# Layer norm in a four-layer attention and FFN kernel: the reciprocal root from the bits of the variance, on VectorE

## The edit

The square root on ScalarE (line 828), its two semaphores and the reciprocal on VectorE (line 1115) go. VectorE shifts the bits of the variance right by one as an unsigned integer, takes them from the constant 0x5F3759DF, reads the result as a float, and makes three Newton steps where there was one. What ScalarE's helper did beside the square root, the gather steps that have to come before a front, stays at its place in the order.

```diff
-            def deviation(f):
+            def rows_before(f):
                 if f is None:
                     return
                 kind, layer, c = phases[fronts[f]]
...
                 if kind == "ffn1" and c >= 3:
                     gather_steps(gather.rest(c - 3))
-                eng.wait_ge(fr_var, f + 1)
-                act(stdev[:, :], vare[:, :], ACT.Sqrt).then_inc(fr_std, 1)
...
-                ts(vare[:, :], mv[:, :, 1], EPS, None, ALU.add).then_inc(fr_var, 1)
-                eng.wait_ge(fr_std, f + 1)
-                own.link(eng.reciprocal(rstd[:, :], stdev[:, :]))
-
-                own.link(tt(newton[:, :], rstd[:, :], rstd[:, :], ALU.mult))
-                own.link(stt(newton[:, :], newton[:, :], -0.5, vare[:, :], ALU.mult, ALU.mult))
-                own.link(stt(rstd[:, :], newton[:, :], 1.5, rstd[:, :], ALU.add, ALU.mult))
+                own.link(ts(vare[:, :], mv[:, :, 1], EPS, None, ALU.add))
+                own.link(ts(halved[:, :], vare[:, :].bitcast(U32), 1, None, ALU.logical_shift_right))
+                own.link(ts(rstd[:, :].bitcast(U32), halved[:, :], -1.0, float(0x5F3759DF), ALU.mult, ALU.add))
+                for _ in range(3):
+                    own.link(tt(newton[:, :], rstd[:, :], rstd[:, :], ALU.mult))
+                    own.link(stt(newton[:, :], newton[:, :], -0.5, vare[:, :], ALU.mult, ALU.mult))
+                    own.link(stt(rstd[:, :], newton[:, :], 1.5, rstd[:, :], ALU.add, ALU.mult))
```

More of the change, by code:

```diff
@@ L146, in build @@
         mv = sb("mv", [P, TI, 2])
-        vare, stdev, newton, rstd = (sb(s, [P, TI]) for s in ("vare", "stdev", "newton", "rstd"))
+        vare, newton, rstd = (sb(s, [P, TI]) for s in ("vare", "newton", "rstd"))
+        halved = sb("halved", [P, TI], U32)
         AC, AN = columns(ATTN_PACK)
@@ L211, in build @@
         ld_late = sem("ld_late")
-        fr_var, fr_std, fr_xn, fr_tp, fr_ev = (sem(s) for s in ("fr_var", "fr_std", "fr_xn", "fr_tp", "fr_ev"))
+        fr_xn, fr_tp, fr_ev = (sem(s) for s in ("fr_xn", "fr_tp", "fr_ev"))
         kv_k, kv_kt, kv_v, kv_z, kv_m, kv_p, kv_wr, kv_rd = (
@@ L832, in kv @@
                 if n == 0:
-                    deviation(0)
+                    rows_before(0)
                 eng.wait_ge(kv_k, layer + 1)
@@ L852, in attn @@
                 if not is_tail(n):
-                    deviation(next_front(n))
+                    rows_before(next_front(n))
                 before = gather.take(STEPS[f"attn{layer or 1}"][1])
```

## What the kernel has to compute

```python
def _layernorm(x, axis=-1, eps=1e-05):
    m = jnp.mean(x, axis=axis, keepdims=True)
    v = jnp.var(x, axis=axis, keepdims=True)
    return (x - m) / jnp.sqrt(v + eps)
```

## Baseline

| | |
|---|---|
| median of three runs | 2024.53 us |
| profiled execution, span | 2025.4 us |
| busy: TensorE matmul | 1400.9 us, 69%, 5070 instructions |
| busy: VectorE | 1255.7 us, 62%, 4181 instructions |
| busy: ScalarE | 415.0 us, 20%, 711 instructions |
| busy: GpSimd | 533.8 us, 26%, 560 instructions |
| chain that ended last, by engine | PE 39%, DVE 26%, DMA 17%, POOL 7%, issue 5%, ACT 3% |

### Profiler output for the unedited kernel

How to read it: one execution, slowest core, us unless ns; L and a number is a source line. 1 busy time by engine, 2 the same in 40 slices (tenths; PEclk the granted TensorE clock), 3 DMA queues, 4 the chain that set the end, 5 groups by cost and what they waited for, 6 DMA issues and landing times.

```text
span 2025.4 us, 16984 instructions
## 1 busy us (share of the span) xinstructions
PE 1400.9 (69%) x5070; PEld 728.6 (36%) x5070; DVE 1255.7 (62%) x4181; ACT 415.0 (20%) x711; POOL 533.8 (26%) x560
## 2 busy tenths in 40 slices
PE   4566689976736556465627657837737788898998
PEld 2233346543312323222313233323414354344544
DVE  3445533433858878886887888878877244321675
ACT  1323341113113122131204203212210411100110
POOL 1000000000057246254426745753740000011000
PEclk8777789988958867786857877867877899999999
DMA  6433300250198468558686996996863102120000
GB/s 137 116 37 53 52 26 1 29 92 12 31 188 185 90 147 193 102 140 194 133 192 174 193 166 154 191 187 120 195 138 52 44 0 68 34 66 27 11 11 21
DMA packets 101196, 202.63 MB, mean 100 GB/s; under 512 B 27568, under 2 KB 65328, under 8 KB 99952
## 3 DMA queue, kind: packets, MB, share of 16 engines
q0 software_dynamic: 40960, 134.25, 29.8%
q1 hardware_dynamic: 60144, 67.30, 17.9%
HBM read 185.58 MB, written 15.73 MB: 99 GB/s over the span
## 4 chain that ended last, share of the span: by engine, by line
PE 39%; DVE 26%; DMA 17%; POOL 7%; issue 5%; ACT 3%; SPq 1%; ACTq 0%; DVEq 0%
DMA bufB<-scr_queries 8%; POOL ring L1539 7%; DVE m L1199 5%; PE psum L693 4%; DMA ring<-in_table,rowid 3%; PE psum L752 3%; DVE x_sb L1048 3%; PE psum L597 3%; PE psum L763 3%; DMA scr_queries<-bufB 2%; PE psum L523 2%; DVE ring L1043 2%; PE psum L634 2%; PE psum L606 2%; PE psum L663 2%
## 5 line engine op out<-in xcount | busy, mean ns | idle before, releaser
L1539 POOL DMA_INDIRECT ring<-in_table,rowid x512 | 508.9, 994 | 764.5 <-DVE prob L1332 329.7
L495 PE MATMUL psum<-bufB 112*128 112x154 bf16 x768 | 109.5, 316 | 224.9 <-DMA bufB<-scr_queries 184.2
L1048 DVE SCALAR_TENSOR_TENSOR x_sb<-ring,ew,x_sb 128x256 f32<-128x256 f32 x512 | 246.5, 481 | 5.0
L1043 DVE CUSTOM_DVE_ANT_0 ring<-xg,ring 128x256 f32<-128x256 f32 x512 | 212.8, 416 | 13.8 <-DMA ring<-in_table,rowid 13.8
L495 PEld LDWEIGHTS psum<-bufB 112*128 112x128 bf16 x768 | 78.6, 132 | 257.3 <-issue 191.0
L1525 POOL TENSOR_TENSOR x_sb<-x_sb,wattn 128x256 f32<-128x256 f32 x32 | 22.0, 721 | 539.8 <-ACTq L276 286.9
L1199 DVE TENSOR_REDUCE m<-psum 128x6 f32<-128x924 f32 x96 | 103.0, 1115 | 86.9 <-PE psum L495 82.0
L663 PE MATMUL psum<-xt,wf 128*128 128x512 f32 x320 | 148.4, 619 | 10.2 <-DVE bufA L1354 9.0
L1127 DVE TENSOR_TENSOR x_sb<-x_sb,psum 128x256 f32<-128x256 f32 x128 | 50.3, 418 | 125.4 <-PE psum L606 45.6
L817 ACT ACTIVATE thalf<-dots 128x4 f32<-128x4 f32 x128 | 26.2, 205 | 452.8 <-DVE dots L1043 452.1
L693 PE MATMUL psum<-wf,xt 128*128 128x512 f32 x256 | 114.3, 603 | 1.1 <-DVE x_sb L1425 1.0
(11 more groups left out here) (225 smaller groups left out, 2252.8 us busy)
## 6 DMA issues: line engine op xcount, KB each, us to landing
bufB<-scr_queries SPq DMA_DIRECT2D x84, 256.0 KB, 10.0
scr_queries<-bufB SPq DMA_DIRECT2D x12, 768.0 KB, 3.7
ring<-in_table,rowid POOLq DMA_INDIRECT x512, 5.8
wf<-in_ffn SPq DMA_DIRECT2D x1, 3848.0 KB, 21.9
wattn<-in_attn SPq DMA_DIRECT2D x3, 1282.0 KB, 7.6
bufB<-scr_keys SPq DMA_DIRECT2D x42, 80.0 KB, 5.2
ring<-in_ffn SPq DMA_DIRECT2D x1, 2696.5 KB, 22.2
bufA<-scr_roll SPq DMA_DIRECT2D x4, 592.0 KB
```

Source lines behind the costliest of these rows:

```text
L495: ins = mm(psum[:, pair + z, at:at + S], queries[0:MROW, h, i * P:(i + 1) * P], keys(b)[0:MROW, h, 0:S], start=True, stop=True)
L1043: return eng.tensor_tensor_reduce(row, xg[c % 3][:, i, :], row, 1.0, 0.0, ALU.mult, ALU.add, dots[:, g % 4, j:j + 1])
L1048: return stt(x, ring[:, GRP * (g % (RING // GRP)) + j, D:2 * D], ew[:, g % 4, j:j + 1], x, ALU.mult, ALU.add)
L1539: eng.indirect_dma_start(ring[:, s * GRP + j, :], None, io["table"], bass.IndirectOffsetOnAxis(ap=rowid[c % 3][:, at + j:at + j + 1], axis ...
```

## Measured

Change in run time: +0.84%.

The kernel after took 2043.37 us (median of five runs, 2040.52 to 2046.45) against 2024.53 us before (five runs, 2021.17 to 2032.82). The ratio is 1.0084 with a 95% interval of 1.0062 to 1.0107: slower by 0.8%. In a second comparison, beside the kernel before, it was 1.0074 (1.0057 to 1.0091). The median lies at the very end of the stated range (0.37 us above it), the increase of 12.5 to 21.7 us is two to three times the forecast 6.5 us, and slower by over 0.5% had been given a chance of 0.32, within 0.5% one of 0.51.

A forecast was written before the change was run, and what follows sets the result against it. It took GpSimd's gather to set the pace for a good part of layers 1 and 2, and four fronts to lie on the chain from 1600 us on; 6 + 4 - 3 = +7 us on 2024.5 gave 2031 us, range 2017 to 2043 us.

The forecast's parts named there:

- The chain takes 2.40 us and a front with a hidden table load gets 1.16 us longer.: At each front, twelve linked VectorE instructions 0.20 us apart replace five; where the load was hidden, 1.16 us are added.
- One with an exposed load gets 0.1 us shorter.: At fronts with the 1.28 us table load exposed, as at 1955 us, the old sequence took 2.52 us; 0.1 us is saved.
- VectorE's own streams grow by 24 us.: Over all 32 fronts, 1.16 us each less 13 us of exposed loads: 24 us more, only part setting the end.
- Layer 0 costs nothing, layers 1 and 2 cost 6 us, for half of their fronts are hidden, and 3 us come back from reloads.: Layer 0's nine fronts lie beside transfers or TensorE; 14 later fronts, half counted, add 6 us; lost reloads give 3 us back.
- The reloads of Exp and Tanh behind the square root held up gather steps, 3 us.: On ScalarE, two reloads on the chain each hold up a gather step's tanh; losing them was counted as 3 us saved.
- From 1600 us on, four fronts on the chain add 4.6 us and two give a little back: 4 us.: From 1600 us on, four fronts on the chain add 4.6 us, two with exposed loads return 0.2 us: about 4 us.
- The strongest way to the other side: Ten reloads of 1.28 us delay gather steps while the gather hides layers 1 and 2's longer fronts: -9 us, 2015 us.

## Afterwards

### Why the prediction was right in direction and too small in size

A front, in what follows, is the layer norm of one chunk of 512 rows with its transpose; there are 32, nine of them in layer 0, 14 in layers 1 and 2 before 1600 us, and nine in the last fifth of the time. q3 (queries), out3 (output) and ffn3 (FFN) are phases of the fourth layer.

The forecast was 2031 us, 6.5 us more than before; measured was 2043.4 us, and 0.74 to 0.84% (15 to 17 us) more in two comparisons. **The main cause is the length of the linked VectorE chain: twelve instructions 0.20 us apart in place of five and a wait of 0.27 us. It is paid in the serial last fifth of the kernel, where the other engines wait for it, and there a lower granted TensorE clock comes on top: 12.9 us in all.** With the square root put back in the nine fronts of that part alone the ratio to the kernel before fell to 1.0015, and that part took 425.5 us, as before (426.2 us), where the kernel after needs 439.1 us. With one Newton step in place of three, six links less, and no square root anywhere, that part took 427.9 us and the whole kernel 0.42% less than before.

- *The chain takes 2.40 us and a front with a hidden table load gets 1.16 us longer.* Right: 2.38 us and 1.14 us at the front near 1600 us. *One with an exposed load gets 0.1 us shorter.* Right within 0.1 us: the chains of the last two fronts got 0.22 us shorter each.
- *VectorE's own streams grow by 24 us.* Right: the chains from the last aggregate to the normalising instruction sum to 59.8 us before and 85.4 us after, 25.6 us more.
- *Layer 0 costs nothing, layers 1 and 2 cost 6 us, for half of their fronts are hidden, and 3 us come back from reloads.* The sum of 3 us agrees with the runs: with the new form in the first 23 fronts alone the kernel was 0.15% slower (interval 0.02 to 0.28%, 0.4 to 5.7 us). But one of its terms is wrong, the next one, so the agreement is in part luck. That layer 0 costs nothing was not measured by itself. Nor do the runs give one price for the chain here: 18.3 us more of it cost 3 to 4 us, while with one Newton step 8.6 us less of it went with about 10 us less time; why is open.
- *The reloads of Exp and Tanh behind the square root held up gather steps, 3 us.* Wrong. With all 23 square root loads and their reloads put back on ScalarE, and nothing waiting for the root, the kernel took no longer than without them (1.0046 against 1.0074 of before). The chain of waits before shows three such reloads (at 1103, 1271 and 1442 us), not two. A piece of the chain says what came last, and not what would come last without it; that other things came nearly together with these reloads is the likely reason, not one that was looked at. ScalarE's wait for the variance, which the change also took away, was not put back, so its worth is open. The Trainium skill, page "ScalarE: Activation LUTs", section "What ACT_TABLE_LOAD costs", has about 1283 ns for the load and about 1380 ns more for a drain at every switch to a different table set. The load is 1283 ns here too; but where the load was exposed in the kernel before, it began at 1955.18 us and the square root at 1956.48 us, 1.30 us later, so the drain is not paid on top of it here.
- *From 1600 us on, four fronts on the chain add 4.6 us and two give a little back: 4 us.* This is the step that failed; the stretch grew by 12.9 us. The chains of the four fronts that were counted got 1.05 to 1.15 us longer each, as forecast. Three more did not lie on the chain of waits of before, and the time grew at them all the same. Two of them, in q3 phases at 1686 and 1735 us, had run beside other work that ended almost together with them: 3.7 us of TensorE's matmuls with ScalarE behind them at the one, a trip of two transfers through HBM of 12.3 us at the other. With 1.05 us more they came last themselves. The chain of waits shows the swap at the second (start us, us, what), before:

```profile
1734.78 2.65 DMA scr_corr<-ring
...
1738.22 8.87 DMA ring<-scr_corr
...
1747.22 3.59 PE psum L741 x8
```

and after, where the transfers are no longer in it:

```profile
1744.86 1.42 DVE stats L1107 x4
...
1750.54 0.67 PE psum L444 x4
...
1752.46 5.19 PE psum L733 x8
...
1759.10 3.62 PE psum L742 x8
```

  The third is the front in the last output phase (out3), at 1833 us, where GpSimd adds the bias to the same rows. There TensorE waits for a transfer and not for the front, and it waited longer, 6.23 in place of 4.57 us (before, then after):

```profile
1837.35 5.10 PE L763 MATMUL psum<-bufA,bufB 128*128 128x512 f32 x6 [4.57 <-DMA bufA<-scr_roll]
```

```profile
1850.92 3.73 PE L764 MATMUL psum<-bufA,bufB 128*128 128x512 f32 x4 [6.23 <-DMA bufA<-scr_roll]
```

  In all five profiles that have the new form with three steps there, its first matmul came 5.1 to 5.6 us behind the start of the front, against 4.2 us with one step and 3.9 and 3.2 us with the square root. The transfer was issued 6.6 to 6.7 us ahead of the front in every one of them; why it lands later beside the longer chain is open. So length brings about 6.5 us by six fronts, and the last two give back 0.4 us. The time from this front to the next grew by 1.15 us, which goes with the transfer and is not shown to be the chain's.
- *Not in the sum at all: the clock.* Behind the longer waits the granted TensorE clock shows the half level (1.2 of 2.4 GHz) for longer: 46.6 us in the last stretch against 27.3 us before. Part of that falls on matmuls that everything waits for. With TensorE kept busy by transposes of the identity while it waited for the four q3 fronts, the part from the first of these to the first ffn3 front took 189.5 us; it is 193.1 us without them, and was 186.0 us before. The added transposes left 3.4 us at the half level in that part, where the kernel after has 17.1 us and the kernel before 6.8 us, so their 3.6 us are more than the change had cost there: 7.1 us less 4.3 us for the four chains leave 2.8 us for the clock. The 6.1 us of the eight chains (6.5 less 0.4), the 1.15 us with the transfer and these 2.8 us make 10 of the 12.9 us. Nearly all of the rest lies in two places where the same matmuls took longer beside more time at the half level: behind the attention front near 1605 us (13.7 against 10.2 us of it), and in the last phases (a span of 3.4 us at 2005 us). The two places before, then after:

```profile
1609.87 36.26 PE L663 MATMUL psum<-xt,wf 128*128 128x512 f32 x80
...
1990.64 7.11 PE L693 MATMUL psum<-wf,xt 128*128 128x512 f32 x16
```

```profile
1613.81 37.13 PE L664 MATMUL psum<-xt,wf 128*128 128x512 f32 x80
...
2004.57 8.81 PE L694 MATMUL psum<-wf,xt 128*128 128x512 f32 x16
```

  These 0.9 and 1.7 us are read from the trace. That the longer waits brought them was not tested, and for the second it is in doubt: with one Newton step, where the chains are shorter than before, the same 16 matmuls took 8.47 us.

The strongest way to the other side, that up to ten reloads delayed gather steps, was refuted by the run that put the loads back, as was the term of 3 us.

### What to carry to other kernels

Moving a small function from another engine to a string of dependent VectorE instructions costs the string, not its work: count the links, multiply by their start-to-start time, and compare with the trip to the other engine, which here, load hidden, was 0.27 us of waiting. Putting 23 table loads and their reloads back behind nobody's wait cost nothing here; so look at the idle time in front of the consumer and not at the number of loads. A piece of work that is not on the chain of waits is free to grow only by the distance to what came last in its place: before counting fronts off the path as free, read what else ends there, and when.

### What the runs showed of the hardware

- VectorE instructions on 128 x 4 elements, each waiting for the one before, start 0.20 us apart, whether on 32-bit integers (shift; multiply and add, 0.17 us busy each) or on floats (0.16 us busy). The Trainium skill, page "VectorE: DVE Perf Modes", section "The TRN2 errata", has it that many small instructions each pay a fixed cost; the trace agrees as far as four numbers per partition take 0.16 us and the normalising instruction on 256 takes 0.41 us.
- An idle time of TensorE that grows by one microsecond (from 5.79 to 6.94 us at the first q3 front, from 0.96 to 2.02 us at a later one) came with more time at the half clock level behind it: 10.2 in place of 6.8 us at the first, 3.4 us in place of none at the later. Shorter waits did not always bring less: with one Newton step the last stretch still had 37.5 us at the half level against 27.3 us before, and was 1.7 us longer despite 3.4 us less of chain.
- Where GpSimd adds on rows beside it, the small VectorE instructions take four times as long. The timeline of the kernel after in the last output phase, while GpSimd's additions run (5.48 us from 1845.36 us on); five of the twelve links took 0.65 us. Before, two did; with one Newton step five of six did, and the chain there took 3.7 us as with the square root, so dropping links gained nothing at this front. The links then start 0.68 us apart, as do GpSimd's eight additions (5.48 / 8 = 0.69 us): one VectorE instruction gets in for each addition. The Trainium skill, page "SBUF — State Buffer", section "SBUF: two separate sides", has the two engines share a pair of ports that is held for a whole instruction; the trace agrees.

```profile
1845.36 5.48 POOL L1524 TENSOR_TENSOR x_sb<-x_sb,wattn 128x256 f32<-128x256 f32 x8 [41.30 <-DVEq L277]
...
1848.18 0.65 DVE L1114 TENSOR_SCALAR rstd<-halved 128x4 uint32<-128x4 uint32 x1
...
1850.89 0.16 DVE L1116 TENSOR_TENSOR newton<-rstd 128x4 f32<-128x4 f32 x1
```

- The part without gathers repeated within 0.7 us across chips for the same form of the fronts (426.2 and 425.5 us with the square root; 439.1, 439.2, 439.1 and 439.1 us with three steps), the part with them only within some 8 us (1602.0 to 1610.2 us).
